# Attention and feed-forward layer on one core: scores as three f16 products, low parts and v on VectorE, packed Newton steps

### What does this kernel compute?

```python
x = tokens                                              # (32, 256, 128)
a = rmsnorm(layernorm(x)) * norm_w
q, k, v = split_heads(a @ Wq), split_heads(k_part(a @ Wkv)), split_heads(v_part(a @ Wkv))
q = q / max(norm(q), 1e-12) * (q_gamma + 1) * 8         # per head and token
k = k / max(norm(k), 1e-12) * (k_gamma + 1) * 8
sim = tanh(einsum('bhid,bhjd->bhij', q, k) / 50) * 50 / 8
x = x + merge_heads(softmax(sim) @ v) @ Wo
h = gelu(layernorm(x) @ binarize(w1).T + b1)
out = x + h @ binarize(w2).T + b2                       # binarize: sign times mean magnitude of the row
```

### What was edited?

The normalized q and k of a pair are written once in f32 (`units`, now a single buffer). ScalarE rounds them to f16 (`units_hi`), VectorE subtracts (`units_lo`, f16), and PE multiplies high by high, high by low and low by high into the same bank in place of the f32 product. The copies of v move from ScalarE to VectorE. The sums of squares now lie in 32 rows, go to DRAM by four transfers and come back as a packed 128 x 128 tile, on which the Newton steps run, all eight in a row at one place (slot 6, place 2) in place of being spread from slot 5, place 4 to slot 6, place 4. The ss jobs, and some v and qk jobs, stand a place or so later. Both k and q now take their gamma in the raw copy. The selector constants become windows into two strips.

```diff
-    [(PREP, "qk", 2), (PREP, "qk", 3), (PREP, "qk", 12), (NORM, "pv", 0), (PREP, "v", 2), (PREP, "ss", 0)],
-    [(PREP, "qk", 13), (PREP, "qk", 14), (PREP, "qk", 15), (NORM, "pv", 1), (PREP, "v", 3), (PREP, "ss", 3)],
-    [(PREP, "qk", 4), (PREP, "qk", 5), (FIN, "wo", 0), (NORM, "pv", 2), (PREP, "v", 4), None],
+    [(PREP, "qk", 2), (PREP, "qk", 3), (PREP, "qk", 12), (NORM, "pv", 0), (PREP, "v", 2), (PREP, "v", 3)],
+    [(PREP, "ss", 0), (PREP, "qk", 13), (PREP, "qk", 14), (NORM, "pv", 1), (PREP, "qk", 15), (PREP, "v", 4)],
+    [(PREP, "ss", 3), (PREP, "qk", 4), (FIN, "wo", 0), (NORM, "pv", 2), (PREP, "qk", 5), None],
...
-    [(PREP, "ss", 1), (PREP, "qk", 10), (PREP, "qk", 11), (NORM, "pv", 4), (PREP, "ss", 2), (FIN, "t2", 0)],
+    [(PREP, "ss", 1), (PREP, "qk", 10), (PREP, "qk", 11), (NORM, "pv", 4), (FIN, "t2", 0), (PREP, "ss", 2)],
...
-    (5, 5): ["newton0"],
-    (6, 0): ["newton1", "newton2"],
-    (6, 1): ["newton3"],
-    (6, 2): ["newton4", "newton5"],
-    (6, 4): ["newton6"],
+    (6, 2): ["norms"],
...
-UNITS_AT = (0, 0, 0, 0, 0, 0, 0, 5)
+UNITS_AT = (0, 0, 0, 0, 0, 0, 0, 3)
+LOWS_AT = (2, 3, 3, 3, 3, 3, 3, 5)
...
-BY_SCALAR = ("qk", "v")
+BY_SCALAR = ("qk",)
...
+            def pack_sums(r, parity, last_ss):
+
+                taken(sp, last_ss)
+                rows = NORM_ROWS // 4
+                for c in range(4):
+                    sp.dma_start(sum_rows[parity, c * rows:(c + 1) * rows, :], sumsq[32 * c:32 * c + rows, :])\
+                        .then_inc(sums_out, 16)
+                sp.wait_ge(sums_out, r * 64 + 64)
+                sp.dma_start(packed[:, :], sum_rows[parity].rearrange("r (b q) -> (r b) q", q=PACKED))\
+                    .then_inc(sums_packed, 16)
...
+            def unit_highs(g, j):
+
+                act.wait_ge(units_ready, g * PAIRS + (j + 1))
+                nc.scalar.activation(units_hi[j % 2][:, :, :], units[:, :, :], ACT.Copy).then_inc(units_high, 1)
...
                     tanh(j, 1)
+                    if j + 1 < PAIRS:
+                        unit_highs(g, j + 1)
                     takes(j, [2])
...
-                for e in range(2):
-                    own = slice(e * DH, (e + 1) * DH)
-                    c = (e * KT + kt) * SEQ
-                    keys = units[j % 2][own, 1, s * SEQ + kt * P:s * SEQ + (kt + 1) * P]
-                    mm = nc.tensor.matmul(score[:, s, c:c + SEQ], keys, units[j % 2][own, 0, s * SEQ:(s + 1) * SEQ],
-                                          start=True, stop=True)
+                hi, lo = units_hi[j % 2], units_lo[j % 2]
+                for n, (keys, queries) in enumerate(((hi, hi), (hi, lo), (lo, hi))):
+                    for e in range(2):
+                        own = slice(e * DH, (e + 1) * DH)
+                        c = (e * KT + kt) * SEQ
+                        mm = nc.tensor.matmul(score[:, s, c:c + SEQ],
+                                              keys[own, 1, s * SEQ + kt * P:s * SEQ + (kt + 1) * P],
+                                              queries[own, 0, s * SEQ:(s + 1) * SEQ], start=(n == 0), stop=(n == 2))
...
+            def inverse_norms(r):
+                norm_guess(r)
+                for step in range(NEWTON_STEPS - 1):
+                    norm_newton(r, step)
...
-                    dve.wait_ge(scores_full, g * (2 * PAIRS) + 2 * (j - 1))
+                    dve.wait_ge(units_low, g * PAIRS + j)
...
+            def unit_lows(g, j):
+
+                dve.wait_ge(units_high, g * PAIRS + (j + 1))
+                nc.vector.tensor_tensor(units_lo[j % 2][:, :, :], units[:, :, :], units_hi[j % 2][:, :, :],
+                                        ALU.subtract).then_inc(units_low, 1)
...
+                elif kind == "v":
+                    t, c = i // 2, (i % 2) * TOK
+                    last = nc.vector.tensor_scalar(v_sb[parity][:, t, c:c + TOK], bank, 1.0 / WSCALE, None, ALU.mult)
```

More of the change, by code:

```diff
@@ L164 @@
 RAW_SINGLE = 12
+NORM_ROWS = 2 * QKT
+PACKED = NORM_ROWS * TOK // P
+SUM_SEL, DEN_SEL = 32 + 6, 32 + 7
 def raw_place(t, parity):
@@ L177, in norm_row @@
 def norm_row(t, e):
-    return 32 * (t % 4) + 2 * (t // 4) + e
+    return NORM_ROWS // 4 * (t % 4) + 2 * (t // 4) + e
 def build(nc, x, wq, wkv, wo, w1, w2, vectors, sel32, out):
@@ L196, in sem @@
             return ctx.enter_context(nc.semaphore(name))
-        consts = sb("consts", [P, P + 4 * 32 + PAIRS * 32 + 2])
+        consts = sb("consts", [P, P + SUM_SEL + DEN_SEL])
         ident = consts[:, 0:P]
-        sum_sel = consts[:, P:P + 128].rearrange("p (i m) -> p i m", i=4)
-        den_sel = consts[:, 2 * P:2 * P + PAIRS * 32].rearrange("p (j m) -> p j m", j=PAIRS)
-        neg_mask = consts[:, 2 * P + PAIRS * 32:2 * P + PAIRS * 32 + 2]
+        sum_sel = [consts[:, P + 6 - 2 * i:P + 38 - 2 * i] for i in range(4)]
+        den_sel = [consts[:, P + SUM_SEL + 7 - j:P + SUM_SEL + 39 - j] for j in range(PAIRS)]
         w_hi = sb("w_hi", [P, 3 * INNER], f16)
@@ L225, in build @@
         sumsq = sb("sumsq", [P, TOK])
-        rnorm = sb("rnorm", [P, TOK])
-        newton = sb("newton", [P, TOK])
+        packed = sb("packed", [P, PACKED])
+        rnorm = sb("rnorm", [P, PACKED])
+        newton = sb("newton", [P, PACKED])
         norms = [sb(f"norms{b}", [P, 2, TOK]) for b in range(2)]
         v_sb = [sb(f"v_sb{b}", [P, NTT, INNER]) for b in range(2)]
-        units = [sb(f"units{b}", [P, 2, TOK]) for b in range(2)]
+        units = sb("units", [P, 2, TOK])
+        units_hi = [sb(f"units_hi{b}", [P, 2, TOK], f16) for b in range(2)]
+        units_lo = [sb(f"units_lo{b}", [P, 2, TOK], f16) for b in range(2)]
         probs = [[sb(f"probs{b}{s}", [P, 2 * KT * SEQ]) for s in range(2)] for b in range(2)]
@@ L252, in build @@
         den_ps = ctx.enter_context(nc.psum_tensor("den_ps", [P, 2 * SEQ], f32))
-        norm_rows = nc.dram_tensor("norm_rows", (2, P, TOK), f32, kind="Internal").ap()
+        sum_rows = nc.dram_tensor("sum_rows", (2, NORM_ROWS, TOK), f32, kind="Internal").ap()
+        norm_rows = nc.dram_tensor("norm_rows", (2, NORM_ROWS, TOK), f32, kind="Internal").ap()
         den_rows = nc.dram_tensor("den_rows", (2, 2, PAIRS, 2, SEQ), f32, kind="Internal").ap()
@@ L279, in build @@
         rnorm_steps = sem("rnorm_steps")
+        sums_out = sem("sums_out")
+        sums_packed = sem("sums_packed")
         norms_out = sem("norms_out")
@@ L282, in build @@
         units_ready = sem("units_ready")
+        units_high = sem("units_high")
+        units_low = sem("units_low")
         scores_full = sem("scores_full")
@@ L340, in load_residual @@
                 sp.dma_start(residual[:, :, :].rearrange("p (s t) d -> p s t d", s=2), x_g[g]).then_inc(res_loaded, 16)
+            def pack_sums(r, parity, last_ss):
[7 more added lines that the diff above has]
+                    .then_inc(sums_packed, 16)
             def norms_to_dram(r, parity):
                 sp.wait_ge(rnorm_steps, r * NEWTON_STEPS + NEWTON_STEPS)
-                sp.dma_start(norm_rows[parity], rnorm[:, :]).then_inc(norms_out, 16)
+                sp.dma_start(norm_rows[parity].rearrange("r (b q) -> (r b) q", q=PACKED), rnorm[:, :])\
+                    .then_inc(norms_out, 16)
             def load_norms(g, j, parity):
@@ L356, in load_norms @@
                     row = norm_row(2 * j, e)
-                    rows = norm_rows[0 if isinstance(r, int) and r == 0 else parity, row:row + 33:32, :]
+                    rows = norm_rows[0 if isinstance(r, int) and r == 0 else parity, row:row + NORM_ROWS // 4 + 1:NORM_ROWS // 4, :]
                     sp.dma_start(norms[j % 2][e * DH:(e + 1) * DH, :, :], rows.partition_broadcast(DH))\
@@ L384, in first @@
                 load_x(1)
+                pack_sums(0, 0, first_job("ss", 1))
                 norms_to_dram(0, 0)
@@ L387, in first @@
                 load_norms(0, 1, 0)
+                pack_sums(1, 1, first_job("ss", 2))
             def store(g):
@@ L412, in iteration @@
                 if prep:
+                    pack_sums(g + 2, b, job_of(g, "ss", SS_ORDER[-1], prep, fin))
                     norms_to_dram(g + 2, b)
@@ L534, in take @@
                 act.wait_ge(work_full, job.number + 1)
[L535 to L538, removed]
+                if kind == "qk":
                     square(job, rank(i, group), group).then_inc(squares_ready, 1)
@@ L543, in take @@
                     target = raw[:, raw_place(i, parity), :]
[L544 to L547, removed]
+                    gamma = (gk if i % 2 else gq)[:, i // 2:i // 2 + 1]
+                    copy = nc.scalar.activation(target, bank, ACT.Copy, scale=gamma)
                 copy.then_inc(work_taken[job.bank], 1)
+            def unit_highs(g, j):
+                act.wait_ge(units_ready, g * PAIRS + (j + 1))
+                nc.scalar.activation(units_hi[j % 2][:, :, :], units[:, :, :], ACT.Copy).then_inc(units_high, 1)
             def gelu(n, last_h):
@@ L559, in first @@
```

(70 more changed lines are left out.)

1 line of the change is left out of this document (removed).

### Where does the old version spend its time?

The page is one execution under the profiler, slowest core; times in us unless marked ns, Lnnn a source line. Parts: engine busy times, 40 slices in busy tenths (PEclk is TensorE's granted clock), DMA queues, the critical chain, the costliest instruction groups (busy, mean ns, idle before and its releaser), DMA issues.

```text
span 1330.3 us, 20253 instructions
## 1 busy us (share of the span) xinstructions
PE 1184.8 (89%) x7560; PEld 575.7 (43%) x7560; DVE 733.2 (55%) x1001; ACT 901.4 (68%) x1203; POOL 480.1 (36%) x551
## 2 busy tenths in 40 slices
PE   6889989899998998989899998989999898997765
PEld 1444444444444444444444444444444444444431
DVE  5565565556456556555656654565655556463533
ACT  6777667686776678677677766668786666865340
POOL 0252525343243433424243342524325253333310
PEclk9999999999999999999999999999999999998887
DMA  3416134260523426152351614426161342605220
GB/s 111 112 33 164 52 97 111 56 168 17 152 71 95 113 56 152 33 137 76 83 136 47 161 33 111 97 67 157 30 163 46 101 107 63 153 23 137 72 71 17
DMA packets 78446, 122.43 MB, mean 92 GB/s; under 512 B 7952, under 2 KB 34576, under 8 KB 78352
## 3 DMA queue, kind: packets, MB, share of 16 engines
q1 hardware_dynamic: 77536, 120.36, 35.3%
q10 hardware_dynamic: 816, 0.80, 0.2%
HBM read 111.95 MB, written 9.18 MB: 91 GB/s over the span
## 4 chain that ended last, share of the span: by engine, by line
PE 59%; DVE 22%; DMA 9%; issue 4%; ACT 3%; SPq 1%; POOL 1%; DVEq 0%; ACTq 0%; POOLq 0%
PE score L693 13%; PE work L651 11%; PE work L631 9%; PE work L612 8%; DMA dens<-den_rows 7%; PE work L636 5%; PE work L675 5%; DVE o_sb L873 4%; DVE units L865 4%; PE work L642 3%; PE den_ps L706 3%; DVE newton L835 2%; DVE hid L901 2%; DVE rnorm L820 1%; DVE newton L833 1%
## 5 line engine op out<-in xcount | busy, mean ns | idle before, releaser
L478 POOL TENSOR_TENSOR key_sums<-probs 128x512 f32<-128x512 f32 x256 | 356.4, 1413 | 653.7 <-ACT probs L578 652.6
L573 ACT ACTIVATE probs<-score 128x1024 f32<-128x1024 f32 x256 | 262.6, 1034 | 140.6 <-PE score L693 140.6
L693 PE MATMUL score<-units 64*128 64x256 f32 x2048 | 276.4, 413 | 26.1 <-DVE units L865 26.1
L578 ACT ACTIVATE probs<-probs 128x1024 f32<-128x1024 f32 x256 | 258.8, 1075 | 0.2
L651 PE MATMUL work<-probs,v_sb 128*64 128x256 f32 x2048 | 250.5, 387 | 1.9 <-ACT v_sb L537 1.9
L693 PEld LDWEIGHTS score<-units 64*128 64x128 f32 x2048 | 201.5, 201 | 107.1 <-issue 54.6
L893 DVE COPY o_sb<-work 128x512 f32<-128x512 f32 x128 | 88.3, 690 | 261.7 <-PE work L651 261.7
L524 ACT ACTIVATE squares<-work 128x512 f32<-128x512 f32 x256 | 156.4, 611 | 47.5 <-PE work L631 46.7
L865 DVE TENSOR_TENSOR units<-raw,norms 128x1024 f32<-128x1024 f32 x128 | 181.5, 1419 | 12.0 <-DMA norms<-norm_rows 11.9
L651 PEld LDWEIGHTS work<-probs,v_sb 128*64 128x64 f32 x2048 | 136.2, 137 | 117.1 <-issue 58.2
L537 ACT ACTIVATE v_sb<-work 128x512 f32<-128x512 f32 x128 | 76.2, 613 | 112.2 <-PE work L636 112.1
(11 more groups left out here) (90 smaller groups left out, 1146.1 us busy)
## 6 DMA issues: line engine op xcount, KB each, us to landing
norms<-norm_rows SPq DMA_DIRECT2D x256, 256.0 KB, 5.0
dens<-den_rows SPq DMA_DIRECT2D x128, 256.0 KB, 4.4
norm_rows<-rnorm SPq DMA_DIRECT2D x17, 256.0 KB, 2.0
x_in<-in_tokens_dram SPq DMA_DIRECT2D x16, 256.0 KB, 3.6
residual<-in_tokens_dram SPq DMA_DIRECT2D x16, 256.0 KB, 2.9
out_dram<-out_sb SPq DMA_DIRECT2D x16, 256.0 KB, 2.3
probs<-in_Wkv_dram SPq DMA_DIRECT2D x2, 512.0 KB, 7.1
den_rows<-rden SPq DMA_DIRECT2D x64, 8.0 KB
```

The costliest lines, as they stand in the source:

```text
L478: nc.gpsimd.tensor_tensor(key_sums[b][:, s, :, :], tiles[:, :, 0, :], tiles[:, :, 1, :], ALU.add)\
L573: nc.scalar.activation(probs[j % 2][s][:, :], score[:, s, :], ACT.Tanh, scale=1.0 / SOFTCLAMP).then_inc(scores_taken, 1)
L578: nc.scalar.activation(probs[j % 2][s][:, :], probs[j % 2][s][:, :], ACT.Exp, scale=SOFTCLAMP * DH ** -0.5).then_inc(probs_ready, 1)
L693: mm = nc.tensor.matmul(score[:, s, c:c + SEQ], keys, units[j % 2][own, 0, s * SEQ:(s + 1) * SEQ], start=True, stop=True)
```

### How fast was the old version?

| what | value |
|---|---|
| time, median of 3 runs | 1327.76 us (1327.1 to 1328.37) |
| the profiled execution's own time, and its span | 1332.06 us, 1330.3 us |
| PE, weight loads of PE | 1184.8 us (89%), 575.7 us (43%) |
| ACT | 901.4 us (68%) |
| DVE | 733.2 us (55%) |
| POOL | 480.1 us (36%) |
| the eight Newton lines on DVE (L820 to L839), together | 113.4 us |
| mean granted TensorE clock | 0.962 of full speed |
| chain that ended last | PE 59%, DVE 22%, DMA 9%, issue 4%, ACT 3% |

### What did the forecast say?

The prediction took PE to bound most slots: 62 us saved on scores, less 37 for fuller ScalarE and VectorE, left 25 us, so 1302 us, with a range of 1262 to 1345.

### What happened to the run time?

The kernel now needs 4.5% more time.

The changed kernel takes 1388.62 us (1388.02 to 1390.27), the kernel before 1328.07 us beside it: a ratio of 1.0447, 95% interval 1.0432 to 1.0462, so some 60 us slower. The profiled execution took 1388.02 us, with a span of 1386.0 us.

A forecast was written before the change was run, and what follows sets the result against it.

The forecast's parts named there:

- The new scores would take 1.45 us a pair: Scores on PE: 24 f16 products, heads overlapping as in f32, take about 1.45 us against 1.94, 0.5 us less.
- The way that the forecast gave for a slower kernel: Scores stay 1.9 us through weight loads; slots 2 and 4 cost a microsecond in 15 groups: about 1358 us; slower 0.30.
- TensorE bounds most slots: Most slots: PE sets their length, being busy 89% of the span and without a gap around the scores.
- 62 us is the credit: Scores of all 128 pairs: 0.5 us less each gives 62 us, most of it not expected to reach the end.
- ScalarE about 55 us busier, VectorE at 930: Helpers: rounding and v copies add some 55 us to ScalarE's 901; VectorE goes from 733 to about 930 us.
- The cost of it, 35 to 40 us: Slots 1 and 4 end by ScalarE, slot 2 by VectorE; 35 to 40 us taken off the gain.
- Shorter Newton steps may give back some of TensorE's 28.8 us: Slots 6 and 7: shorter steps may return some of PE's 28.8 us wait for VectorE; two transfers may take it again.
- the sum: Whole kernel: 62 - 37 = 25 us gained, about 1302 us.

### Why was the prediction wrong?

The main cause of the 60 us: the change shortens work of TensorE that did not set the end, and pays with work on ScalarE and VectorE that stands, in their fixed order, in front of what TensorE waits for. In the profiled executions TensorE's busy time fell by 38 us (1184.8 to 1147.2) and its idle time rose by 93 (145.5 to 238.8). The shorter products alone, put into the kernel before, made it 6 us faster (0.9952 of its time, 0.9925 to 0.9979), although they take 0.52 us less for each of 128 pairs, 67 us in all. Moving v from ScalarE to VectorE alone made it 42 us slower (1.0315). Taking the rounding copy from ScalarE to GpSimd in the changed kernel gave back 32 us (1.0447 to 1.0206). These numbers do not add, since the parts meet in the same waits. The granted clock is part of them: TensorE spent 102 us at its lower level before, 142 in the changed kernel, and with v moved alone it was busy 24.5 us longer for the same matmuls.

Point by point:

- The new scores would take 1.45 us a pair, since the two heads overlap: right, 1.42 us measured. The way that the forecast gave for a slower kernel, products that overlap less and a microsecond more in slots 2 and 4, did not come so: the products overlap, slot 2 grew by 2.1 us but slot 3 shrank by 0.8, and slot 4 stayed. The time ended on that side for another reason.
- TensorE bounds most slots, so 62 us is the credit: this is the step that failed. It was read from 89% busy and from scores with no gap around them. But no gap only says that nothing else was later there. In the kernel before, TensorE waited 13 times for the last division before wo, the output projection, 14.2 us in all, and that row was passed over. Four slots in a row end at wo, and wo starts when the softmax sums have gone through VectorE's reciprocal, DRAM, four loads and four divisions: 27.7 us after the group's first scores. With the shorter products alone it starts at 27.9. Where the clock stayed at its higher level, slots 0 to 2 were half a microsecond shorter each, and slot 3 gave most of it back as a wait, 35.6 us in all. And the clock stayed there less: slot 0 took 9.0 us at a mean granted clock of 0.81 in eight of fourteen groups, 7.4 in the others, and TensorE's busy time fell by 50 us and not by 67.
- ScalarE about 55 us busier, VectorE at 930: right in busy time (68 us more, and 929.1). The cost of it, 35 to 40 us, was mis-sized too: the change is 60 us slower and the products alone 6 us faster, so the rest cost some 66 us. It was thought of as a ScalarE or VectorE that runs full in slots 1, 2 and 4. What counts is what each new instruction stands in front of. ScalarE's rounding copy of 1.07 us stands in front of the take, the copy of a job's result that frees its PSUM bank, of a qk job in slots 0, 1, 2, 4 and 5: with the rounding done by GpSimd, slots 0, 1 and 4 take 7.4 to 7.8 us at the full clock in place of 8.0 to 8.2. The v copies stand in front of the reciprocal in slot 0 (its end goes from 8.4 to 9.75 us at the full clock with v moved alone), in front of the hidden layer's takes in slot 6, and at the start behind VectorE's wait for the first norms.
- Shorter Newton steps may give back some of TensorE's 28.8 us of waiting for the take of pv: the other way, 59.4 us. The packed steps take 70 us in all in place of 113, but all eight now stand at one place in front of that take, and two of them take 1.24 us in place of 0.29. This is read from the trace; the packing was not run alone.
- The start was not in the sum: 9.4 us before the first scores, and 9.1 in the first group. The first norms come 2.9 us later, and the subtraction and five copies of v stand behind VectorE's wait for them.

Moving the reciprocal back in front of the v copies in the changed kernel, or putting its job order back, gained nothing (1391.6 and 1389.4 us): in slots 0 to 3 the job order, ScalarE's takes and the chain of divisions end within a microsecond of each other, so that each hides the others. That last is read from the traces: at the full clock wo starts at 28.3 to 29.4 us in all three kernels. How much of the changed kernel's loss is v's and how much the subtraction's was not tried; that v is a large part of it rests on the run with v moved alone in the kernel before.

### What carries over to other kernels?

An engine that is 89% busy need not be what sets the end: look in each stage for the waits that are already there, short ones too, since work taken away in front of such a wait may only lengthen it. Before moving work to an engine with free time, write down what stands behind it in that engine's order, and follow that to the bank, the transfer or the reduction that somebody waits for. To learn what a shorter product is worth, time it with its helpers left out before paying for them.

### What did the runs show of the hardware?

- VectorE's steps on 128 x 128 with two SBUF operands took 1.24 us beside GpSimd's sums of probs and 0.29 us otherwise. The Trainium skill, "SBUF — State Buffer", Terms, says that the two engines share a pair of SBUF ports, held for a whole instruction while the other waits; the trace agrees, two steps in a row each as long as one of GpSimd's two instructions of 2.55 us together.
- TensorE's clock was granted at two levels, 1.2 and 2.4 GHz, and it was at the lower one behind some short waits and not behind others of the same length. With the products alone wo took 8.60 us behind a wait of 2.41 us and 7.11 behind one of 2.51. With v moved alone slot 0 took 9.6 us at a mean of 0.82 and 7.9 at 1.00, both behind a wait of 1.48 us. The time at the lower level went from 102 us to between 140 and 184 in the profiled execution of every variant, the one with less work for TensorE among them. What decides between the two was not tried.
- GpSimd rounded 128 x 1024 to f16 in 1.12 us, nearly as fast as ScalarE (1.07).
